# Tables of gathered items from 36 gathers of ten edges, the tail item picked out by a mask

### What does this kernel compute?

```python
def _gcn_conv(x, W, b, src, dst, n):
    h = x @ W
    ...  # self loops are added to src and dst
    deg = segment_sum(ones, dst_sl)
    dinv = where(deg > 0, rsqrt(deg), 0.0)
    msgs = h[src_sl] * (dinv[src_sl] * dinv[dst_sl])[:, None]
    return segment_sum(msgs, dst_sl, num_segments=n) + b

h = relu(_gcn_conv(_layernorm(x), edge_index, W1, b1))    # 6250 nodes, 256 features, 206250 edges
h = relu(_gcn_conv(h, edge_index, W2, b2))
x = x + h
...  # x + top-2 of 8 experts on layernorm(x)
```

### Which lines change?

The tables of a quarter were 9 entries a partition and the tail entries came by nine gathers of their own. Now each of the 36 gathers takes ten edges a partition where it took nine: partition p starts at edge 9p (or 3p in the last, shorter quarter), plus a carry that makes the tenth entry of the right lanes fall on the tail items, and a mask multiplied in and summed over the four quarters picks the tail item of each partition. VectorE's 18 subtractions for the lanes become two. GpSimd makes 22 gathers ahead of the self loop of block 0 (24 before), and the others start at step 16 (14 before), so 10 of them stand between the loops of blocks 0 and 1 (12 before) and 4 behind that of block 1 (9 before).

```diff
--- before
+++ after
@@ -114,7 +114,7 @@
 ADJ_HALF, ADJ_RING = (BLOCKS + 1) // 2, 3
 TAKE_FROM, TAKE_END = 50, 505
 TAKE_AT = [TAKE_FROM + items[0] * (TAKE_END - TAKE_FROM) // len(TAKES) for items in TAKES_OF]
-TABLES_FIRST, TABLES_AT, TABLES_DONE, TAKES_BEGIN = 24, 14, 44, 3 * P // SPAN + 1
+TABLES_FIRST, TABLES_AT, TABLES_DONE, TAKES_BEGIN = 22, 16, 44, 3 * P // SPAN + 1
 assert ROUNDS % HOT_ROUNDS == 0 and TAKES[0][1] < 0
 BANKS_D = DENSE * P // SPAN
 COLS_D = BANKS_D // P
@@ -455,13 +455,16 @@
         start_val = sb("m_start_val", [P, 8, BANK_ITEMS], fp32)
         starts = sb("m_starts", [P, QUARTERS + 1], fp32)
         take_i = sb("m_take_i", [P, QUARTERS], i32)
-        tail_i = sb("m_tail_i", [P, TAKEN], i32)
-        take_at = sb("m_take_at", [P, 2], fp32)
+        take_at = sb("m_take_at", [P, 8], fp32)
+        carry_i = sb("m_carry_i", [P, 4], i32)
+        carried_i = sb("m_carried_i", [P, 4], i32)
+        carried = sb("m_carried", [P, 4], fp32)
+        tail_of_lane = sb("m_tail_of_lane", [P, 4], fp32)
+        tail_parts = sb("m_tail_parts", [P, TAKEN, 2, 4], fp32)
+        tails = sb("m_tails", [P, TAKEN, 2], fp32)
         quarter_i = sb("m_quarter_i", [P, 1], i32)
         quarter = sb("m_quarter", [P, 1], fp32)
         quarter_end = sb("m_quarter_end", [P, 1], fp32)
-        tail_at = sb("m_tail_at", [P, 1], fp32)
-        tail_last = sb("m_tail_last", [P, 1], fp32)
         tail_f = sb("m_tail_f", [P, 2, TAKEN], fp32)
         take_base = sb("m_take_base", [P, QUARTERS], i32)
         rstd = sb("m_rstd", [P, BLOCKS], fp32)
@@ -497,9 +500,8 @@
         tail_oh = sb("m_tail_oh", [P, 2, P], fp16)
         k.hots = TAKE_HOTS
         own_slots = x_even[:].bitcast(fp16)
-        spare = x_even[:].rearrange("p r d -> p (r d)").bitcast(i32)[:, TAKE_OWN * D - 2 * (QUARTERS * ROUNDS + TAKEN):]
-        taken = spare[:, 0:2 * QUARTERS * ROUNDS].rearrange("p (s j k) -> p s j k", s=QUARTERS, k=2)
-        tails = spare[:, 2 * QUARTERS * ROUNDS:].rearrange("p (g k) -> p g k", k=2)
+        spare = x_even[:].rearrange("p r d -> p (r d)").bitcast(i32)[:, TAKE_OWN * D - 2 * QUARTERS * (ROUNDS + 1):]
+        taken = spare.rearrange("p (s j k) -> p s j k", s=QUARTERS, k=2)
         assert nc.sbuf_base <= k.oh_at, nc.sbuf_base - k.oh_at
         ps = st.enter_context(nc.psum_tensor("mp", [P, BANKS * BANK], fp32))
         ps_o = [pb(f"mp_o{q}", [P, 2 * D], fp32) for q in range(2)]
@@ -687,6 +689,7 @@
                                     pattern=[[-1, P]], channel_multiplier=1).then_inc(io_done, 1)
             nc.gpsimd.affine_select(out=k.tri_h[:], in_=k.ones[:], compare_op=ALU.is_gt, fill=0.0, base=0,
                                     pattern=[[1, P]], channel_multiplier=-1).then_inc(io_done, 1)
+            nc.gpsimd.iota(carry_i[:], pattern=[[-1, 4]], base=3, channel_multiplier=1).then_inc(io_done, 1)
             nc.gpsimd.iota(take_base[:], pattern=[[QUARTER, QUARTERS]], base=DENSE * P, channel_multiplier=0).then_inc(io_done, 1)
             nc.gpsimd.iota(cells_i[:].rearrange("p (h d) -> p h d", d=STEP), pattern=[[1, BLOCKS], [BLOCKS, STEP]],
                            base=0, channel_multiplier=0).then_inc(io_done, 1)
@@ -703,18 +706,13 @@
                     start = bass.IndirectOffsetOnAxis(ap=first_i[:, c, j:j + 1], axis=0)
                     pool.indirect_dma_start(out=edges[:, c, j, :], out_offset=None, in_=k.io["edges"], in_offset=start).then_inc(got[c], 16)
 
-            pool.wait_ge(starts_ready, 7)
+            pool.wait_ge(starts_ready, 2)
             pool.wait_ge(norm_ready, BLOCKS)
 
             def take_table(s):
 
-                if s < QUARTERS:
-                    start = bass.IndirectOffsetOnAxis(ap=take_i[:, s:s + 1], axis=0)
-                    out = taken[:, s].rearrange("p j k -> p (j k)")
-                else:
-                    start = bass.IndirectOffsetOnAxis(ap=tail_i[:, s - QUARTERS:s - QUARTERS + 1], axis=0)
-                    out = tails[:, s - QUARTERS, :]
-                pool.indirect_dma_start(out=out, out_offset=None, in_=k.io["edges"], in_offset=start).then_inc(taken_in, 16)
+                start = bass.IndirectOffsetOnAxis(ap=take_i[:, s:s + 1], axis=0)
+                pool.indirect_dma_start(out=taken[:, s].rearrange("p j k -> p (j k)"), out_offset=None, in_=k.io["edges"], in_offset=start).then_inc(taken_in, 16)
             for s in range(TABLES_FIRST):
                 take_table(s)
 
@@ -732,7 +730,7 @@
                                         in_offset=bass.IndirectOffsetOnAxis(ap=k.take_src[:, c:c + 1], axis=0)).then_inc(took_in[r], 16)
 
             def together():
-                takes, tables = iter(range(len(TAKES))), iter(range(TABLES_FIRST, QUARTERS + TAKEN))
+                takes, tables = iter(range(len(TAKES))), iter(range(TABLES_FIRST, QUARTERS))
                 i = next(takes)
                 for n in range(STEPS):
                     for b in range(DENSE):
@@ -791,7 +789,7 @@
             dve.wait_ge(signs, COLS - SEEK_V)
             tiles(slice(SEEK_V, COLS), -0.5, 0.5 * EDGE_TILES - 1.0)
 
-            dve.wait_ge(io_done, 8)
+            dve.wait_ge(io_done, 9)
             nc.vector.tensor_scalar(k.self_loop[:], k.ident[:], COUNT_SCALE, None, ALU.mult).then_inc(cells_ready, 1)
             nc.vector.tensor_copy(k.ident_h[:], k.ident[:])
             nc.vector.memset(starts[:, QUARTERS:], float(EDGES + TAKE_MOST - TAKE_LAST))
@@ -799,14 +797,16 @@
             nc.vector.tensor_copy(k.lane_f[:], ints[:])
             nc.vector.tensor_copy(k.item_id[:], item_i[:])
             link(nc.vector.tensor_copy(cells[:], cells_i[:]))
-            for n, most in enumerate((ROUNDS, SHORT)):
-                nc.vector.tensor_scalar(take_at[:, n:n + 1], k.item_id[:, 0:1], float(most), None, ALU.mult)
-            link(nc.vector.tensor_single_scalar(quarter_i[:], item_i[:, 0:1], P - QUARTER, ALU.bitwise_and))
+            nc.vector.tensor_single_scalar(carried_i[:], carry_i[:], 2, ALU.arith_shift_right)
+            link(nc.vector.tensor_single_scalar(quarter_i[:], item_i[:, 0:1], 3, ALU.bitwise_and))
+            nc.vector.tensor_copy(carried[:], carried_i[:])
             link(nc.vector.tensor_copy(quarter[:], quarter_i[:]))
-            nc.vector.tensor_scalar(quarter_end[:], quarter[:], float(QUARTER), None, ALU.add)
-            link(nc.vector.tensor_tensor(tail_at[:], k.item_id[:, 0:1], quarter[:], ALU.subtract))
-            nc.vector.tensor_scalar(tail_last[:], tail_at[:], float(SHORT * P), None, ALU.add)
-            link(nc.vector.tensor_scalar(tail_at[:], tail_at[:], float(ROUNDS * P), None, ALU.add))
+            nc.vector.tensor_scalar(quarter_end[:], quarter[:], float(QUARTER), float(QUARTER), ALU.mult, ALU.add)
+            nc.vector.tensor_scalar(tail_of_lane[:], k.lane_f[:, 0:4], quarter[:, 0:1], None, ALU.is_equal)
+            for n, qs, most in ((0, slice(0, 4), ROUNDS), (4, slice(0, 3), ROUNDS), (7, slice(3, 4), SHORT)):
+                at = nc.vector.scalar_tensor_tensor(take_at[:, n:n + qs.stop - qs.start], bc(k.item_id[:, 0:1], [P, qs.stop - qs.start]),
+                                                    float(most), carried[:, qs], ALU.mult, ALU.add)
+            link(at)
 
 
 
@@ -850,14 +850,11 @@
 
                 dve.wait_ge(starts_sum, 1)
                 link(nc.vector.tensor_copy(starts[:, 0:QUARTERS], ps_starts))
-                for n, ss in enumerate((slice(0, QUARTERS - 1), slice(QUARTERS - 1, QUARTERS))):
-                    nc.vector.tensor_scalar(take_i[:, ss], starts[:, ss], take_at[:, n:n + 1], None, ALU.add).then_inc(starts_ready, 1)
-                for q in range(4):
-                    part, n = slice(q * QUARTER, (q + 1) * QUARTER), TAKEN - q // 3
-                    nc.vector.tensor_scalar(tail_i[part, 0:n], starts[part, q:4 * n:4], tail_at[part, 0:1], None,
-                                            ALU.add).then_inc(starts_ready, 1)
-                nc.vector.tensor_scalar(tail_i[part, TAKEN - 1:], starts[part, QUARTERS - 1:QUARTERS], tail_last[part, 0:1], None,
-                                        ALU.add).then_inc(starts_ready, 1)
+                for n, ss in ((0, slice(0, QUARTERS - 4)), (4, slice(QUARTERS - 4, QUARTERS))):
+                    gs = (ss.stop - ss.start) // 4
+                    nc.vector.tensor_tensor(take_i[:, ss].rearrange("p (g q) -> p g q", q=4),
+                                            starts[:, ss].rearrange("p (g q) -> p g q", q=4),
+                                            bc(take_at[:, None, n:n + 4], [P, gs, 4]), ALU.add).then_inc(starts_ready, 1)
                 over = long[:, COLS * BANK_ITEMS:]
                 link(nc.vector.tensor_tensor(over, starts[:, 1:], starts[:, 0:QUARTERS], ALU.subtract))
                 nc.vector.tensor_scalar(over, over, TAKE_MOST + 0.5, None, ALU.is_gt)
@@ -945,12 +942,18 @@
             def takes():
 
                 n = QUARTERS * ROUNDS
```

(20 more changed lines are left out.)

### What does the profiler show before the change?

How to read it: one execution, slowest core, us unless ns; L and a number is a source line. 1 busy time by engine, 2 the same in 40 slices (tenths; PEclk the granted TensorE clock), 3 DMA queues, 4 the chain that set the end, 5 groups by cost and what they waited for, 6 DMA issues and landing times.

```text
span 1870.6 us, 40261 instructions
## 1 busy us (share of the span) xinstructions
PE 1765.7 (94%) x13381; PEld 1142.0 (61%) x13382; DVE 1301.4 (70%) x3343; ACT 737.1 (39%) x1718; POOL 1205.7 (64%) x1227
## 2 busy tenths in 40 slices
PE   6688999999999998999999999999999999999996
PEld 4544555555555554444444444448888999999984
DVE  7967767777777752566667667769987766766663
ACT  6653545554555450111121211215455444444442
POOL 5587777777887734777677776515664665666542
PEclk9899999999999999999999999999999999999998
DMA  8454665556556548989888887773332233233321
GB/s 284 147 186 141 208 224 194 199 191 215 203 189 210 203 149 293 330 296 340 301 317 286 268 287 265 258 281 86 52 51 42 47 52 50 49 52 49 50 38 19
DMA packets 129573, 332.16 MB, mean 178 GB/s; under 512 B 21488, under 2 KB 82224, under 8 KB 121984
## 3 DMA queue, kind: packets, MB, share of 16 engines
q1 hardware_dynamic: 48768, 172.73, 25.6%
q0 software_dynamic: 54880, 119.23, 25.0%
q10 hardware_dynamic: 25760, 38.02, 5.8%
HBM read 217.37 MB, written 112.53 MB: 176 GB/s over the span
## 4 chain that ended last, share of the span: by engine, by line
PE 51%; DVE 4%; DMA 3%; issue 1%; POOL 1%; ACT 1%; ACTq 0%; POOLq 0%; DVEq 0%
PE rp_bank L2112 16%; PE rp_bank L2881 13%; PE rp_bank L2862 13%; PE rp_bank L2150 2%; PE rp_bank L2955 2%; DMA r_raw<-in_L_ffn_W_dram 1%; PE rp_bank L2970 1%; PE rp_bank L2846 1%; PE rp_bank L356 1%; POOL r_took L2008 1%; PE rp_bank L2140 1%; DVE r_pre L2336 0%; DMA r_took<-rows_d,take_src 0%; DMA w<-w_parts 0%; DVE r_junk L2336 0%
## 5 line engine op out<-in xcount | busy, mean ns | idle before, releaser
L1106 PE MATMUL mp_o<-rows,m_counts 128*128 128x512 f16 x1960 | 489.8, 381 | 18.0 <-ACT m_counts L1224 15.6
L2112 PE MATMUL rp_bank<-rows,adj_ring 128*128 128x512 f16 x1960 | 446.4, 380 | 5.0 <-PEq L201 5.0
L2008 POOL DMA_INDIRECT r_took<-rows_d,take_src x327 | 346.6, 1060 | 141.7 <-issue 88.9
L1224 ACT ACTIVATE m_counts<-mp 128x490 f16<-128x490 f32 (+4 forms) x544 | 292.2, 559 | 308.2 <-PE mp L1135 296.7
L2112 PEld LDWEIGHTS rp_bank<-rows,adj_ring 128*128 128x128 f16 x1960 | 188.7, 98 | 220.0 <-issue 14.0
L731 POOL DMA_INDIRECT m_x_even<-rows_d,take_src x219 | 262.4, 1198 | 83.6 <-issue 57.1
L982 DVE TENSOR_TENSOR m_oh_lane<-lane_b,m_edge_lane 128x1920 f16<-128x1920 bf16 x171 | 198.4, 1160 | 145.4 <-PE mp L1135 143.1
L1106 PEld LDWEIGHTS mp_o<-rows,m_counts 128*128 128x128 f16 x1960 | 169.6, 98 | 178.4 <-issue 32.1
L2862 PE MATMUL rp_bank<-f_xt,w 128*128 128x256 f16 x2304 | 259.5, 273 | 2.4 <-DMA w<-w_parts 2.4
L2881 PE MATMUL rp_bank<-w,f_hh 128*128 x2304 | 259.7, 273 | 0.0
L2862 PEld LDWEIGHTS rp_bank<-f_xt,w 128*128 x2304 | 225.4, 98 | 28.2 <-issue 2.6
(11 more groups left out here) (366 smaller groups left out, 1935.7 us busy)
## 6 DMA issues: line engine op xcount, KB each, us to landing
adj<-m_counts SPq DMA_DIRECT2D x40, 1568.0 KB
adj_ring<-adj SPq DMA_DIRECT2D x40, 800.0 KB, 6.2
adj_ring<-adj SPq DMA_DIRECT2D x40, 768.0 KB, 5.3
r_raw<-in_L_ffn_W_dram ACTq DMA_DIRECT2D x16, 1024.0 KB, 10.2
w_parts<-r_parts ACTq DMA_DIRECT2D x8, 1024.0 KB, 7.6
w<-w_parts SPq DMA_DIRECT2D x8, 1024.0 KB
rows<-in_x_turned_dram SPq DMA_DIRECT2D x7, 896.0 KB, 6.7
rows_d<-rows SPq DMA_DIRECT2D x7, 896.0 KB
```

What stands on the lines that cost most here:

```text
L1106: mm = nc.tensor.matmul(ps_o[q], counts[:, q, s, :], k.rows[0][:, s, :], start=i == 0, stop=i == BLOCKS - 1)
L1224: last = nc.scalar.activation(counts[:, q, :, lo - b * P:hi - b * P].rearrange("p h (a d) -> p h a d", d=STEP), items[:, :, (lo - first_ds ...
L2008: pool.indirect_dma_start(out=took(r), out_offset=None, in_=k.rows_d[1], in_offset=bass.IndirectOffsetOnAxis(ap=k.take_src[:, c:c + 1], ax ...
L2112: mm = nc.tensor.matmul(ps_o[b % 2], adj[:, m % ADJ_RING, at:at + P], rows[:, s, :], start=s == 0, stop=s == BLOCKS - 1)
```

### What were the times without the change?

| | before |
|---|---|
| median of 3 runs | 1869.09 us (1868.44 to 1870.79) |
| profiled execution | 1873.17 us, span 1870.6 us |
| mean granted TensorE clock | 0.988 |
| busy share of the span: TensorE, VectorE, ScalarE, GpSimd | 94%, 70%, 39%, 64% |
| TensorE busy from 200 to 620 us (rest of layer one) | 412.23 of 420 us, granted clock 1.00 |
| TensorE in 40 slices of the span, tenths busy | 6688999999999998999999999999999999999996 |
| row gathers of layer one on GpSimd (line 731) | 327, mean 1198 and 1207 ns |

### Did it help?

Faster: a run takes 0.55% less time than it did.

| | median, us | ratio to the kernel before, 95% interval |
|---|---|---|
| before, first comparison | 1869.94 (4 runs, 1868.44 to 1872.96) | |
| changed | 1859.47 (4 runs, 1858.53 to 1860.23) | 0.9945 [0.992, 0.9969] |
| before, second comparison | 1869.39 (9 runs, 1866.29 to 1876.18) | |
| changed | 1858.27 (6 runs, 1854.94 to 1863.11) | 0.9941 [0.992, 0.9962] |

The change makes the kernel 10.5 and 11.1 us faster. The profiled execution took 1860.23 us, its span is 1858.2 us.

The account below looks back on a forecast made before the run. TensorE bounds the kernel almost everywhere but stands still between 131 and 150 us. Waits of 5.1, 3 to 4 and 1.0 us plus 1 to 2 of clock: 10 to 13, less about 1; forecast 1858 us, 1853 to 1865.

Parts of the forecast that it names:

- the table wait: VectorE's 17.6 us wait for the last tail gather: tables in at about 131 or 132 us, not 143.5.
- what reaches the end: Behind the 131 to 150 us stretch TensorE is 98% busy, so nearly all the gain should reach the end.
- TensorE's 5.1 us wait for one-hots: TensorE, waiting for VectorE's one-hots behind the last tail gather: all 5.1 us go.
- TensorE's 4.5 us wait for an eviction: TensorE, waiting for ScalarE's eviction behind the store of block 1: 3 to 4 of 4.5 us go.
- the loops: GpSimd's self loops: loop 0 at about 101.4 us, not 104.75; loop 1 5 to 6 us earlier, at about 125.
- the gather of 8.47 us: On GpSimd, one of the 12 gathers ahead of block 1's self loop, which starts only at 130.51 us.
- VectorE's work on the tables: VectorE's mask and sum of the tail items add less than merging its 18 small operations into two saves.
- the clock: TensorE's granted clock, 0.75 between 131 and 150 us: 1 to 2 us come back.
- 1.0 of loop 1: TensorE's 1.0 us wait for loop 1, the self loop of block 1, goes.

### Why the time held, and which steps did not

**The main cause.** The nine tail gathers were the cost. With nine gathers of the same size put back into the changed kernel, and nothing else, it took 1866.76 us, 0.9995 [0.9981, 1.0009] of the kernel before, against 0.9945 and 0.9941 without them. The chain is in the traces: nine gathers take 0.94 us each on GpSimd, one every 1.25 us, so the tables come 10 us later (136.9 against 126.5 us); VectorE, which makes one-hots for all banks in one queue, waits 12.7 us for them instead of 1.4; its one-hots run out and TensorE waits 7.9 us, with half the clock behind it. Packing the tails alone, with 24 gathers ahead of the self loop of block 0 as before, brought 0.9954 [0.9939, 0.9969]; moving the gathers alone, with the nine tail gathers left, was worth nothing (1.0002 [0.9986, 1.0018]).

**Right: the table wait and what reaches the end.** The prediction had TensorE's 5.1 us wait for one-hots vanish when the nine gathers go; it did. TensorE's 4.5 us wait for an eviction, of which 3 to 4 us were to go, went to 0.6. The prediction also had the rest of layer one pass the gain on because TensorE is 98% busy there. In the first trace of each kernel TensorE was 15.8 us ahead at the self loop of block 3 (159.81 against 175.60 us) and still 15.4 us at the start of layer two.

**Right in direction, too small: the loops.** The prediction let the self loop of block 0 (loop 0) come at 101.4 us, bounded by its evictions, and that of block 1 (loop 1) at 125 us. They came at 98.0 and 116.6 us. Two things were misjudged. First, block 0's evictions were over earlier: in the first trace of the kernel before, the last of them, 392 columns for the block's last eight destinations, was done by 97.7 us. An eviction of block 1 is what ends at 101.4 us there. Second, the gather of 8.47 us was taken as a fixed cost between the loops, while it hangs on what SyncE does: the store of block 0 waits for loop 0, and three row stores wait behind it. SyncE's timeline, first before, then changed:

```profile
105.21 0.35 SPq L647 DMA_DIRECT2D adj<-m_counts  x1
105.60 5.15 SPq L636 DMA_DIRECT2D rows_d<-rows  x3
```

```profile
98.47 0.35 SPq L649 DMA_DIRECT2D adj<-m_counts  x1
103.03 7.76 SPq L638 DMA_DIRECT2D rows_d<-rows  x3
```

When loop 0 is late, they leave together, the DMA engines are full until 118 us (share 0.98 to 1.06 from 106 us on), and the gather stands until 117.8 us. With loop 0 at 98.0 us the store leaves alone, the row stores follow from 103.0 us, and no gather takes over 2 us. Sending block 0's store behind the row stores, in a kernel with the packed gathers and 24 of them ahead of loop 0, also removed the long gather (1.99 us was the longest, in one execution), which speaks for the pile of stores as the cause. Full DMA engines alone are not enough: in a second trace of the kernel before their share was 1.06 from 100 to 106 us, and no gather there took over 1.3 us. What more it takes is not shown. With that store moved layer two started no earlier, because TensorE then waited 3.3 us for the eviction behind the later store.

**Wrong: VectorE's work on the tables was to shrink.** The prediction said that the mask and sum add less than 18 small operations merged into two save. The merged two took 3.06 us, the 18 had taken 3.04: two operations of 324 elements a partition handle as many elements as 18 of 36, and cost the same. With mask, sum and copies the work from the first table operation to the last grew from 3.9 to 5.0 us. It cost TensorE little, since the tables came so early that no matmul waited for one-hots.

**Too small: the clock.** 1 to 2 us were expected back. In the first trace of the kernel before, the 4.5 us wait is followed by a stretch of 136 to 142 us at a granted clock of 0.61, and the 5.1 us wait by one of 149.5 to 156 us at 0.63; both mix the two levels, 1.2 and 2.4 GHz. From start to start, the matmuls behind the first wait took 4.25 us (136.81 to 141.06 us), and the same ones in the changed kernel 2.39 us; those behind the second took 4.66 us (150.01 to 154.67 us), and as many in the changed kernel 2.61 us: 3.9 us in all. In the changed kernel the clock stays at 1.00 from 131 to 150 us. The Trainium skill, "TensorE: Matmul & The Clock Gate", section "What's actually happening", says that the throttled state is the default and activity releases it; the trace agrees, as between 124 and 165 us the granted clock was below 1.00 only in and behind these two waits.

**Not seen: the start.** Two VectorE operations instead of seven compute the start indices of the gathers. The step from the copy of the starts to the flag that lets all engines go on took 4.76 us in the changed kernel and 5.99 us before: 1.2 us that were not in the sum. TensorE was still 0.9 us ahead at 113 us (the same 35 matmuls start at 113.05 and 113.93 us). How much of it reaches the end is not shown; the kernel with nine gathers put back has the shorter start too and gained nothing.

**Why an undersized sum gave the right time.** This was partly luck. The prediction's terms, as written, add up to 10.1 to 12.1 us, not to 10 to 13, and it took 11. In the first trace of each kernel they measured 5.1 us of one-hots, 3.9 of the eviction, 1.0 of loop 1, 3.9 of the clock and 1.2 of the start: about 15 us, close to the 15.4 us by which layer two began earlier. But that trace of the kernel before, at 1873.17 us, was one of its longer executions. In a second one no gather took 8 us, TensorE waited only 2.1 us for one-hots, and layer two began at 707.9 us instead of 717.0; the changed kernel's two traces had it at 701.6 and 700.6 us. So the gain in layer one is 6 to 16 us from execution to execution, and the medians lie between, at 10.5 and 11.1 us. From the start of layer two to the end the traces differ too, by 5 us (1151.5 to 1156.6 us). In layer one the two traces of the kernel before differ in how many gathers were lengthened beside VectorE's work: nine of the 24 ahead of loop 0 took over 1.5 us in the one, three in the other. What decides this at the start stays open.

### What carries over to other kernels?

A small indirect gather costs its issue time on GpSimd whatever it brings, so read what waits at the end of GpSimd's queue, and make the gathers fewer and wider before you move them. Before a long instruction is booked as a fixed cost, look at what the other queues issued just before it: the 8 us gather came with stores that one late self loop had let pile up, and went when they were spread out. And take a second trace of the kernel before when a sum rests on one queue's exact times: here two traces of the same program differ by 9 us in one layer.

### What did the runs show of the hardware that was not expected?

A gather of one edge a partition took 0.94 us on GpSimd, one of ten edges 0.95 us, both with VectorE at rest. While VectorE worked, part of them took 1.6 to 1.9 us, most of these beside one-hots. The Trainium skill, "SBUF — State Buffer", section "SBUF: two separate sides", describes a port pair that VectorE and GpSimd share as "an exclusive lock, not a bandwidth split"; the trace agrees that gathers lengthen only beside VectorE's work: in the first trace of the kernel before they go from 1.6 us to 0.95 us at 127 us, when VectorE begins to wait for the tables.

A gather issued while 4.3 MB of stores (one of 1568 KB and three of 896 KB) stood in SyncE's queue held GpSimd for 8.47 us and, in another kernel, for 8.48 us, and let go when those transfers had drained; with the same stores spread out the longest took 1.99 us. So an engine that only issues a DMA seems to be held by another engine's DMAs; by which mechanism the runs do not show.
